# Stacking split q and k through HBM: channel-major columns, writes by part, and six reads of 8 KB rows

## What was changed

The columns of q and k (of the weights, the bias and the context keys, rearranged on the host) go from an order of head halves, pairs of heads and channels to one of channels first, with the eight heads of a half innermost. The rotary tables are repeated to that order, so that GpSimd's rotary operations read and write runs of 64 elements. Each part is written to HBM by its own DMA when it is staged (steps -16, -14 and -12 in place of one write at -12), into a tensor of six slots. Each side is then read by three DMAs, each of 32 rows of 8 KB: row r of the read goes to partition c + 3r. For k two of the three sources are one slot read twice. The reads are issued at the steps -10 and -9 in place of -10 and -8.

```diff
--- before.py
+++ after.py
@@ -58,10 +58,12 @@
         reach(eng, self.sem, self.done(name, b))
 
 
-PART_ROWS = (("hi", "mid", "hi", "mid", "hi", "lo"), ("mid", "mid", "lo", "hi", "hi", "hi"))
-PART = {"hi": 0, "mid": 1, "lo": 2}
+WRITTEN = (slice(1, 4, 2), slice(2, 5, 2), slice(0, 6, 5))
+READ_Q = (slice(1, 3), slice(1, 3), slice(0, 2))
+READ_K = (slice(3, 4), slice(4, 5), slice(3, 6, 2))
 ITEMS = 2 * B
 HALF_H = H // 2
+PAIR = RH * HALF_H
 QUARTETS = H // G
 VA = 4
 LEAD = 56
@@ -93,7 +95,7 @@
     slot_tok = nc.dram_tensor("slot_tok", (SLOTS, 1), I32, kind="Internal").ap()
     rows = nc.dram_tensor("rows", (ROWS, ROW), F32, kind="Internal").ap()
     xt_dram = nc.dram_tensor("xt_dram", (P, K2, NTOK), F32, kind="Internal").ap()
-    stk = [nc.dram_tensor(f"stk{i}", (2, P, 3 * 2 * N), BF16, kind="Internal").ap() for i in range(2)]
+    stk = [nc.dram_tensor(f"stk{i}", (6, P, 2 * N), BF16, kind="Internal").ap() for i in range(2)]
 
     stack = ExitStack()
     with stack:
@@ -122,8 +124,8 @@
         arena = sb("arena", [P, 5632])
         z = arena[:, 0:1024].rearrange("p (t n) -> p t n", t=T)
         ez = arena[:, 1024:2048].rearrange("p (t n) -> p t n", t=T)
-        rc = arena[:, 2048:2560].rearrange("p (h i e) -> p h i e", i=2, e=RH)
-        rs = arena[:, 2560:3072].rearrange("p (h i e) -> p h i e", i=2, e=RH)
+        rc = arena[:, 2048:2560].rearrange("p (g k m) -> p g k m", k=2, m=PAIR)
+        rs = arena[:, 2560:3072].rearrange("p (g k m) -> p g k m", k=2, m=PAIR)
         r = [arena[:, 3072 + 512 * tt:3584 + 512 * tt] for tt in range(T)]
         wq_sb = arena[:, 4096:5632].rearrange("p (k n) -> p k n", k=K2)
 
@@ -158,8 +160,8 @@
         before = asb("before", [P, E], BF16)
         bl_sb = asb("bl_sb", [P, K2])
         wl_sb = asb("wl_sb", [P, K2, 3])
-        sin_sb = asb("sin_sb", [P, T, RH])
-        cos_sb = asb("cos_sb", [P, T, RH])
+        sin_sb = asb("sin_sb", [P, T, PAIR])
+        cos_sb = asb("cos_sb", [P, T, PAIR])
         bq_part = [asb(f"bq_part{i}", [96, 3 * C], BF16) for i in range(2)]
         b3 = asb("b3", [96, 3 * C], BF16)
         sel = asb("sel", [96, P], BF16)
@@ -283,11 +285,11 @@
 
         def slots(ap):
 
-            return ap.rearrange("p (a b d) -> p b a d", a=HALF_H, b=2)
+            return ap.rearrange("p (a b d) -> p b d a", a=HALF_H, b=2)
 
         def placed(ap):
 
-            return ap.rearrange("p (b a d) -> p b a d", a=HALF_H, b=2)
+            return ap.rearrange("p (b d a) -> p b d a", a=HALF_H, b=2)
 
         def unsplit(i, u):
 
@@ -316,7 +318,7 @@
                     yield i, u
 
         TURN_AT = (-18, -16, -14)
-        WRITE_AT, READ_AT = -12, (-10, -8)
+        WRITE_AT, READ_AT = (-16, -14, -12), (-10, -9)
         STATS, AGGR, ROOT, NORM = (-55, -39), (-54, -38), (-47, -37), (-42, -32)
         XN_TURN = -41
         MASKS = -4
@@ -357,7 +359,7 @@
 
         def stacked_count(i):
 
-            return sum(16 * (13 if j >= B else 12) for j in range(i % 3, i + 1, 3))
+            return sum(16 * (7 if j >= B else 6) for j in range(i % 3, i + 1, 3))
 
         with nc.Block() as block:
             @block.sync
@@ -391,22 +393,23 @@
                 eng.dma_start(rows[NTOK:ROWS, :].rearrange("(p a) n -> p a n", a=2), zrow).then_inc(init_st, 16)
                 eng.dma_start(y[NTOK:ROWS, :].rearrange("(p a) n -> p a n", a=2), zrow[:, :, 0:C]).then_inc(init_st, 16)
 
-                def write_parts(i):
-                    eng.wait_ge(staged, 3 * i + 3)
-                    if i >= 2:
+                def write_part(i, p):
+                    eng.wait_ge(staged, 3 * i + p + 1)
+                    if i >= 2 and p == 0:
                         eng.wait_ge(stacked[(i - 2) % 3], stacked_count(i - 2))
-                    eng.dma_start(stk[i % 2].rearrange("s r n -> r s n"), stg[:].rearrange("p s a n -> p s (a n)"))\
+                    eng.dma_start(stk[i % 2][WRITTEN[p]].rearrange("s r n -> r s n"), stg[:, :, p, :])\
                         .then_inc(stk_st[i % 2], 16)
 
                 def read_parts(i, side):
                     if side == 0:
-                        eng.wait_ge(stk_st[i % 2], 16 * (i // 2 + 1))
+                        eng.wait_ge(stk_st[i % 2], 48 * (i // 2 + 1))
                         reach(eng, rescored, H * (i - 2))
                     dst = (qT, kT)[side][i % 3]
-                    src = stk[i % 2][side].rearrange("(h d) (a n) -> d h a n", d=D, a=3)
-                    for j, name in enumerate(PART_ROWS[side]):
-                        eng.dma_start(dst[j * D:(j + 1) * D, :, :].rearrange("r (h b) n -> r h (b n)", b=2),
-                                      src[:, :, PART[name], :]).then_inc(stacked[i % 3], 16)
+                    for c, two in enumerate((READ_Q, READ_K)[side]):
+                        src = stk[i % 2][two].rearrange("x (d a) n -> d x (a n)", d=D)
+                        if two.stop - two.start == 1:
+                            src = src.to_broadcast([D, 2, H * N])
+                        eng.dma_start(dst[c:DATA:3, :, :], src).then_inc(stacked[i % 3], 16)
                     if side == 1 and i >= B:
                         b = i - B
                         if b == 0:
@@ -443,8 +446,8 @@
                         put_rows(*got)
                     for i, side in once(n, READ_AT, 0, ITEMS):
                         read_parts(i, side)
-                    if (i := at(n, WRITE_AT, 0, ITEMS)) is not None:
-                        write_parts(i)
+                    for i, p in once(n, WRITE_AT, 0, ITEMS):
+                        write_part(i, p)
                     if (i := at(n, VALUES + 2, B, ITEMS - 2)) is not None:
                         load_ctx(i - B + 2)
                     if n == H * B - 2:
@@ -656,7 +659,7 @@
 
                 def stage(i, p):
                     eng.wait_ge(turned, 3 * i + p + 1)
-                    reach(eng, stk_st[(i - 1) % 2], 16 * ((i - 1) // 2 + 1))
+                    reach(eng, stk_st[(i - 1) % 2], 48 * ((i - 1) // 2 + 1))
                     a.activation(stg[:, :, p, :], xb16.rearrange("p (s n) -> p s n", s=2), ACT.Copy).then_inc(staged, 1)
 
                 def split_hi(i, u):
@@ -988,8 +991,8 @@
                     pl.tensor_copy(nms[g][:, :, 1, :], upper(nmr)).then_inc(max_split, 1)
 
                 def turn_pairs(i, tt, tab, dst, done):
-                    pairs = z[:, tt, :].rearrange("p (h e two) -> p h two e", two=2, e=RH)
-                    wide = tab[:, tt, :].unsqueeze(1).to_broadcast([P, 2 * H, RH])
+                    pairs = z[:, tt, :].rearrange("p (g k m) -> p g k m", k=2, m=PAIR)
+                    wide = tab[:, tt, :].unsqueeze(1).to_broadcast([P, 4, PAIR])
                     for k in range(2):
                         ins = pl.tensor_tensor(dst[:, :, k, :], pairs[:, :, k, :], wide, ALU.mult)
                     ins.then_inc(done, 1)
@@ -1021,9 +1024,9 @@
                             eng.wait_ge(sined, 2 * i + tt + 1)
                             reach(eng, rest_made, 2 * (i - 1) + tt + 1)
                             reach(eng, hi_made, 2 * (i - 1) + tt + 1)
-                            whole = r[tt].rearrange("p (h d) -> p h d", d=D)
-                            pl.tensor_tensor(whole[:, :, 0:RH], rc[:, :, 0, :], rs[:, :, 1, :], ALU.subtract)
-                            pl.tensor_tensor(whole[:, :, RH:D], rs[:, :, 0, :], rc[:, :, 1, :], ALU.add).then_inc(roped, 1)
+                            whole = r[tt].rearrange("p (g k m) -> p g k m", k=2, m=PAIR)
+                            pl.tensor_tensor(whole[:, :, 0, :], rc[:, :, 0, :], rs[:, :, 1, :], ALU.subtract)
+                            pl.tensor_tensor(whole[:, :, 1, :], rs[:, :, 0, :], rc[:, :, 1, :], ALU.add).then_inc(roped, 1)
                     for i, u in split_at(n, REST_AT):
                         eng.wait_ge(hi_made, 2 * i + u + 1)
                         reach(eng, mid_made, 2 * (i - 1) + u + 1)
@@ -1479,9 +1482,10 @@
         second = w2.transpose(0, 2, 1).reshape(n, FT, P, C).transpose(0, 2, 1, 3).reshape(n, P, -1)
         return np.concatenate([first, second], axis=2)
 
-    order = np.arange(C).reshape(H // 2, 2, D).transpose(1, 0, 2).reshape(C)
-    columns = np.concatenate([order, C + order, 2 * C + np.arange(C)])
-    keys = np.concatenate([order, C + np.arange(C)])
+    turned = np.arange(C).reshape(HALF_H, 2, RH, 2).transpose(1, 3, 2, 0).reshape(C)
+    columns = np.concatenate([turned, C + turned, 2 * C + np.arange(C)])
+    keys = np.concatenate([np.arange(C).reshape(HALF_H, 2, D).transpose(1, 2, 0).reshape(C), C + np.arange(C)])
+    cos_t, sin_t = (np.repeat(t, HALF_H, axis=1) for t in (cos_t, sin_t))
 
     arrays = {
         "x": g["x"], "ctx_2048": g["ctx_2048"][:, :, keys], "itok_Bx1_68_817": g["itok_Bx1_68_817"],
```

## The program it belongs to

```python
q = jax.nn.elu(q) + 1.0
k = jax.nn.elu(k) + 1.0
q = _apply_rope(q, sin, cos)      # x1 = x[..., ::2], x2 = x[..., 1::2]
k = _apply_rope(k, sin, cos)
attn = jnp.einsum('bhnd,bhmd->bhnm', q, k) * scale
attn = jax.nn.softmax(attn, axis=-1)
...
logits = jnp.einsum('bhqd,bhkd->bhqk', Q, Kh) + b      # the cross attention
weights = jax.nn.softmax(logits, axis=-1)
```

## Baseline

| | |
|---|---|
| time, median of 3 runs | 1868.67 us (1863.31 to 1874.28) |
| time of the profiled execution | 1881.88 us |
| its span | 1880.2 us |
| TensorE busy | 1615.5 us, 86% |
| VectorE busy | 959.4 us, 51% |
| GpSimd busy | 958.5 us, 51% |
| ScalarE busy | 723.8 us, 38% |
| stk<-stg, 32 writes of 768 KB, issue to landing | 3.4 us |
| qT<-stk and kT<-stk | 192 reads of 128 KB each |

### Its profile

The page is one execution under the profiler, slowest core; times in us unless marked ns, Lnnn a source line. Parts: engine busy times, 40 slices in busy tenths (PEclk is TensorE's granted clock), DMA queues, the critical chain, the costliest instruction groups (busy, mean ns, idle before and its releaser), DMA issues. The chain is left out here.

```text
span 1880.2 us, 35110 instructions
## 1 busy us (share of the span) xinstructions
PE 1615.5 (86%) x12306; PEld 1279.2 (68%) x12306; DVE 959.4 (51%) x2176; ACT 723.8 (38%) x1355; POOL 958.5 (51%) x1206
## 2 busy tenths in 40 slices
PE   4689999996778777878499995999999999999997
PEld 2355555553344444444388885999999999999997
DVE  5778888886778888887654331211121112111111
ACT  2467666665556555555333330111111111111111
POOL 5656565653325655564677771444444444444443
PEclk9889999998888888888699997999999999999999
DMA  6556555568867776675211102777777777777774
GB/s 175 93 89 103 95 94 93 86 96 149 148 116 121 140 145 119 130 108 101 100 24 46 45 24 82 249 253 245 241 262 248 235 235 251 257 245 251 257 242 127
DMA packets 136665, 287.65 MB, mean 153 GB/s; under 512 B 30404, under 2 KB 111492, under 8 KB 128228
## 3 DMA queue, kind: packets, MB, share of 16 engines
q1 hardware_dynamic: 109924, 262.41, 53.7%
q0 software_dynamic: 26624, 23.76, 7.6%
HBM read 234.79 MB, written 49.82 MB: 151 GB/s over the span
## 5 line engine op out<-in xcount | busy, mean ns | idle before, releaser
L654 ACT ACTIVATE ex<-bank 128x512 f32<-128x512 f32 x512 | 301.1, 597 | 284.2 <-PE bank L513 280.2
L784 DVE TENSOR_REDUCE nm<-bank 128x2 f32<-128x512 f32 x512 | 345.3, 683 | 118.8 <-PE bank L476 117.4
L1448 DVE TENSOR_TENSOR gTe<-bank,sge 128x480 f32<-128x480 f32 x128 | 84.1, 657 | 590.1 <-ACT sge L1424 590.1
L1336 POOL DMA_INDIRECT out<-yse,idx x128 | 184.8, 1444 | 382.5 <-DVE yse L1439 320.7
L476 PE MATMUL bank<-kT,qT 99*128 99x256 bf16 x1024 | 213.3, 292 | 156.5 <-DVE nm L784 83.7
L476 PEld LDWEIGHTS bank<-kT,qT 99*128 99x128 bf16 x1024 | 78.1, 101 | 314.3 <-DVE nm L784 139.2
L1379 PE MATMUL bank<-xgT,ew 128*128 128x160 f32 x1536 | 226.9, 305 | 20.0 <-DMA ew<-in_ew 19.4
L1379 PEld LDWEIGHTS bank<-xgT,ew 128*128 128x128 f32 x1536 | 216.2, 194 | 25.5 <-issue 23.1
L1424 ACT ACTIVATE sge<-bank 128x480 f32<-128x480 f32 x128 | 73.0, 570 | 410.1 <-PE bank L1379 410.1
L1379 PE MATMUL bank<-xgT,arena 128*128 128x160 f32 x1536 | 220.3, 300 | 1.9 <-DMA arena<-in_ew 1.7
L1379 PEld LDWEIGHTS bank<-xgT,arena 128*128 128x128 f32 x1536 | 211.0, 190 | 3.7 <-issue 3.1
(11 more groups left out here) (168 smaller groups left out, 2477.5 us busy)
## 6 DMA issues: line engine op xcount, KB each, us to landing
ew<-in_ew SPq DMA_DIRECT2D x32, 2304.0 KB, 9.0
arena<-in_ew SPq DMA_DIRECT2D x32, 2304.0 KB, 8.7
stk<-stg SPq DMA_DIRECT2D x32, 768.0 KB, 3.4
qT<-stk SPq DMA_DIRECT2D x192, 128.0 KB
kT<-stk SPq DMA_DIRECT2D x192, 128.0 KB
cx<-in_ctx SPq DMA_DIRECT2D x16, 512.0 KB, 6.5
rows<-row SPq DMA_DIRECT2D x16, 320.0 KB, 5.6
xt_dram<-xnT SPq DMA_DIRECT2D x16, 256.0 KB, 5.4
```

What stands on the lines that cost most here:

```text
L654: a.activation(ex[:, h % (2 * G), :], bank[2 + h % 2][:], ACT.Exp, scale=float(D) ** -0.5)\
L784: v.tensor_reduce(nm[:, :, h], bank[h % 2][:].rearrange("p (t n) -> p t n", t=T), AX, ALU.max, negate=True).then_inc(max_found, 1)
L1336: pl.indirect_dma_start(out=y, out_offset=bass.IndirectOffsetOnAxis(ap=idx[k][:, c:c + 1].bitcast(U32), axis=0), in_=yse[par][:, c, :], in ...
```

## Measured

Change in run time: -2.5%.

| | before | after |
|---|---|---|
| time, median | 1866.03 us (1863.31 to 1874.28, 4 runs) | 1820.55 us (1817.29 to 1822.22, 4 runs) |
| profiled execution | 1881.88 us | 1822.22 us |
| its span | 1880.2 us | 1820.5 us |
| TensorE busy | 1615.5 us | 1601.0 us |
| VectorE busy | 959.4 us | 957.4 us |

The ratio is 0.9753 (95% interval 0.9726 to 0.9781), 45.5 us by the medians. Every engine executes as many instructions in either kernel. The profiled execution of the kernel before was slower than its median, so the two spans differ by more (59.7 us) than the medians: TensorE's idle time fell by 45.2 us (264.7 to 219.5) and its busy time by 14.5.

A forecast was written before the change was run, and what follows sets the result against it. The prediction took the score matmul's wait for the stacked q and k as the bound, 66.2 us of idle TensorE. Counting 33 of 43.9 us and 8 of 22.3 us, 41 us together, it forecast 1828 us, range 1802 to 1858.

The forecast's parts named there:

- What bounded the kernel: Attention stages: the score matmul waits for stacked q and k, TensorE idle 43.9 us for kT and 22.3 for bias row.
- Why the reads would be faster: Stack reads: 192 rows of 8 KB for 1,536 of 1 KB would raise the busy rate from 164 towards 323 GB/s.
- the 164 GB/s: Attention stage: busy rate of DMA engines with many small rows, from 97 GB/s at a share of 0.59.
- 4.9 us at 323 GB/s: Transfer of one item's two stacks once issued, at the expert stage's busy rate; landing some 6 us earlier.
- The prediction's strongest way to a slower time: 32-row reads spread badly or three writes delay row maxima: 0.8 us lost per item, 1894 us; slower given 0.07.
- Fewer issues: Stack reads of one item: six issues for twelve, about 3 us of issuing at 0.5 us each, from 5.95 us.
- Writes by part and GpSimd's straight runs: Staging and rotary work: writes by part take little from the path, GpSimd's straight-run operands are off it; no size given.
- The sum: TensorE's waits in attention: 33 of 43.9 us and 8 of 22.3 us counted as gained, 41 us together.
- What was said of VectorE: Attention stages: VectorE holds TensorE next, so only 8 of the 22.3 us for the bias row are gained.

## Looking back

### Why the prediction's time was right and its reason wrong

**The main cause of the gain is where the reads land.** Before, each read of the stack filled 16 neighbouring partitions; after, the rows of a read lie on every third partition. The kernel before with only the destination changed to every sixth partition, its 1 KB rows, twelve reads, single write and column order kept, took 1818.2 us where it had taken 1867.1 (ratio 0.9738, 0.9716 to 0.976), and the full change took 1820.6. The other way round, the full change with its 8 KB rows read into 16 neighbouring partitions, by twelve reads, took 1855.7 us (ratio to the kernel before 0.994, 0.9914 to 0.9966). With the destination alone changed the hardware DMA queue moved the same 109,924 packets and 262.41 MB, and their time fell from 53.7% to 42.6% of the engines' span. An issue became longer by it, 0.64 us for 0.45, but that is not the cause: the full change with 1 KB rows on neighbouring partitions had issues of 0.63 us, moved 123 GB/s and took 1892.4 us.

**What bounded the kernel: right.** The prediction named the wait of the first score for the stacked q and k, 43.9 us for the reads of kT and 22.3 us for the bias row queued behind them. They fell to 0.8 and 2.8 us. Between 140 and 440 us, where the wait for kT was to vanish, it went from 20.8 us to nothing. Every engine executed as many instructions as before.

**Why the reads would be faster: wrong.** This is the step that failed. The prediction took the rate of the expert stage, 323 GB/s when busy, against 164 in the attention stage, put the difference down to row size (1 KB against 8 KB), and carried it over. But the weight loads of the expert stage differ from the stack reads in more than one way: their rows are long, one load carries 2304 KB for 128, and they go to 128 partitions at once. The stack reads of 8 KB rows on 16 neighbouring partitions moved at 136 GB/s, about the 143 of the kernel before; reads of 1 KB rows on spread partitions moved at 198 to 199 GB/s. The windows bear the same sign: on neighbouring partitions the DMA share was 1.05 to 1.10 at 136 to 143 GB/s, so the engines were full and slow; on spread ones with 1 KB rows it was 0.66 to 0.70 at 198 to 199.

Nor were the 164 GB/s a rate of the reads. Single microseconds of the kernel before, one in the write of the stacks to HBM and one in the reads (the last two numbers are the DMA share and GB/s):

```profile
300.00:301.00 1.00, 1.00 (x7) 0.49 (x6) 1.00 (x2) 0.52 (x2) 1.00 (x2) 1.00 1.01 415
309.00:310.00 1.00, 1.00 (x13) 0.47 (x12) 1.00 (x2) 0.80 (x2) 0.94 (x1) 1.00 1.14 136
```

The write, from 128 partitions in rows of 3 KB, moved three times what the reads moved at a like share, and the average over 100 us hid this. That the forecast time came out near was luck: 4.9 us at 323 GB/s were forecast for the transfer and about 6 us at 254 GB/s measured, for another reason than the one given.

**The spread was named only as a risk.** The prediction's strongest way to a slower time was that the new 32-row reads spread badly. It looked at the spread of the new reads, and not at that of the old ones, which was the fault to be mended.

The Trainium skill's page "SBUF — State Buffer", section "Door 1: The DMA port swizzle", says that DMA bandwidth depends on how many of 16 SBUF ports the partitions reach, that four neighbouring partitions share a port, and gives, for 1 MiB, 104 GB/s for partitions 0 to 15 and 189 for 0 to 31. The direction agrees with the 123 to 143 GB/s on neighbouring partitions and the 198 to 199 on spread ones seen here. The lower figure does not: twelve reads, each into one block of 16 neighbouring partitions, moved 18 to 38% faster than 104. That the ports are the reason is the page's account; the runs show the effect of the partitions and not what is behind it.

**Fewer issues: right in number, without effect.** Six reads were issued in 3.8 us where twelve took 5.5 to 6 (3 us was forecast). But twelve reads to every sixth partition, issued in 7.7 us, gave the same time (1817.4 us in the changed kernel, 1818.2 us in the kernel before). In the changed kernel the data of an item lands some 6 us ahead of its first score.

**Writes by part and GpSimd's straight runs: right that they are off the path.** With the three writes issued together at the old step the change took 1820.1 us, the same. GpSimd's rotary operation hardly became shorter, 778 ns for 785, and the kernel with the old column order and the spread reads took 1818.2 us.

**The sum: right in total, by errors that cancel.** Of the 43.9 us, 33 were counted as gained and 43.1 went; of the 22.3 us, 8 were counted and 19.5 went; together 41 against 62.6. What was said of VectorE, that it holds TensorE next, is seen in the wait of the score for the maxima, which grew from 80.9 to 100.1 us: 19.2 us given back. That leaves 43.4 us of waiting, against 41 forecast. The sum put a second term at nothing, the clock. In the two profiled executions TensorE's busy time fell by 14.5 us (1615.5 to 1601.0) with as many instructions, and its mean granted clock rose from 0.933 to 0.946. In the kernel before, a wait of 3.0 us for the reads of kT was followed by some 4 us at a granted clock of 0.63 and 0.52; from 140 to 386 us the mean was 0.97 before and 1.00 after. The three profiled kernels that read into neighbouring partitions had 1614 to 1618 us of busy TensorE at 0.931 to 0.938, the five that spread the reads 1597 to 1603 us at 0.944 to 0.948. The profiled spans differ by 59.7 us (45.2 idle, 14.5 busy) and the medians by 45.5; how those 45.5 divide is not known, as one execution of each kernel was profiled. The time forecast was 1828 us (1802 to 1858), the time measured 1820.6.

**Where the time came from.** In the kernel before, the reads of the items 10 and 15 were issued at 302.28 and 429.05 us, 25.4 us an item; after, at 276.54 and 392.38 us, 23.2 us an item. In the last seven items of the cross attention an item took 27.1 us before and 26.7 after: there VectorE was the busiest engine before, 163 of 190 us, and TensorE waited 43.9 us for its maxima and not for the stacks. So the gain lies in the self attention and in the passage from one attention to the other, where the DMA share had been 0.79.

**Left open.** With 1 KB rows spaced 3 KB apart on neighbouring partitions, the changed kernel took 1892.4 us, 36.7 more than with 8 KB rows and 1.4% above the kernel before (1.0093 to 1.018). Row size and spacing changed together in that pair, so what of it is row size is not known; on spread partitions rows of 1 KB took no longer than rows of 8 KB (1817.4 and 1820.6 us). Where the 13 us come from that the change with 8 KB rows on neighbouring partitions still gained was not separated. Reads to every second partition of 32, the only edit to the kernel before, took 1819.9 us; whether 32 partitions are as good as 96 stays open, as twelve issues of 0.64 us each leave no more than about 200 GB/s in either case.

### What to carry to other kernels

When a load into SBUF is slow, look at which partitions one DMA fills before looking at its row size: interleaving the destination, here one subscript, took 49 us off a kernel of 1867 us while layout, rows and number of DMAs stayed. A high DMA share at few GB/s says that the engines are full and slow, but not why. An average over a long window can mix fast and slow transfers, so read the rate where the transfer stands alone. A faster transfer elsewhere in the kernel is a fair yardstick only if it differs in one property. When a change has several parts, try the cheapest alone in the kernel before: the spread needed none of the rest of this one. When TensorE's waits go, look at its granted clock too: its busy time may fall with them.

### What the runs showed of the hardware that was not expected

The same reads of 1 KB rows moved at 143 GB/s on 16 neighbouring partitions with the DMA share at 1.10, and at 198 to 199 GB/s on every second or every sixth partition with the share at 0.66 to 0.67: by share and rate, a byte cost the engines more than twice the time on neighbours.

The issue of one DMA was not of one length either: 0.45 us for the reads of the kernel before, 0.64 us for the same reads to every sixth partition, and 0.62 us for the change's reads of 32 rows. The spread alone does not set it, as reads into 16 neighbouring partitions took 0.44 us with rows of 8 KB and 0.63 us with rows of 1 KB spaced 3 KB apart. With twelve issues, 0.64 us each holds the stacks to about 200 GB/s (an estimate, 128 KB by 0.64 us); what makes an issue longer was not tried.

A wait of TensorE cost more than its length. Of nine waits of 1.3 to 3.0 us for the reads of kT in the kernel before (180 to 400 us), five were followed by some microseconds at a granted clock as low as 0.50, the lower of TensorE's two levels (1.2 of 2.4 GHz).
